# A two-layer D4-equivariant convolution kernel: five of nine tap products summed on TensorE in the second image, all nine in its last granule

## The diff under test

A table gives each granule its split: in image 0 four products go to TensorE and five to GpSimd as before; in image 1 five and four, so that GpSimd makes three additions; in the last granule TensorE sums all nine, GpSimd none, and VectorE's five closing additions are gone. The ring of four buffers for TensorE's products stays. In image 1 GpSimd issues the `sum_p` store of the granule before ahead of its first addition (before: after it), and the `acc` store after its first addition (before: after its third). VectorE makes image 1's nine products in one go; in image 0 it still holds the last two back until the next granule.

```diff
@@ -61,17 +61,19 @@
 
 
 
-D_TAPS, P_TAPS = (0, 1, 2, 3), (4, 5, 6, 7, 8)
-NP = len(P_TAPS)
+SPLITS = {4: ((0, 1, 2, 3), (4, 5, 6, 7, 8)), 5: ((0, 1, 2, 3, 4), (5, 6, 7, 8)), 9: (tuple(range(TAPS1)), ())}
+ON_PE = [4] * (GRANS * UNITS) + [5] * (GRANS * UNITS - 1) + [9]
+D_TAPS, P_TAPS = [SPLITS[n][0] for n in ON_PE], [SPLITS[n][1] for n in ON_PE]
+P_FIRST = [sum(len(p) for p in P_TAPS[:g]) for g in range(len(ON_PE) + 1)]
+A_FIRST = [sum(max(len(p) - 1, 0) for p in P_TAPS[:g]) for g in range(len(ON_PE) + 1)]
 P_RING = 3
 D_RING = 4
 RING_BANKS = 3
-P_LATE = (3, 4)
+P_LATE = 3
 HALF = 512
 WV_BANKS = 5
 ACC_RING, SUM_RING, COPY_RING = 2, 2, 4
-NADD = NP - 1
-OWN_AT, SUM_AT = 3, 1
+OWN_AT, SUM_AT = {4: 3, 5: 1}, {4: 1, 5: 0}
 
 IRR = 4
 CHUNKS, CPX = 8, 512
@@ -646,7 +648,7 @@
     tap_ready = sem("tap_ready")
     p_ready = sem("p_ready")
     p_added = sem("p_added")
-    d_ready, pe_spent, last_summed = sem("d_ready"), sem("pe_spent"), sem("last_summed")
+    d_ready, pe_spent = sem("d_ready"), sem("pe_spent")
     copied = [sem(f"copied{r}") for r in range(COPY_RING)]
     own_stored = [sem(f"own_stored{r}") for r in range(ACC_RING)]
     sum_stored = [sem(f"sum_stored{r}") for r in range(SUM_RING)]
@@ -664,9 +666,9 @@
     LAST_GRANULE = B * N_GRAN - 1
 
 
-    PRODUCTS = [(g, tap) for g in range(B * N_GRAN) for tap in D_TAPS]
+    PRODUCTS = [(g, tap) for g in range(B * N_GRAN) for tap in D_TAPS[g]]
     D_COUNT = {product: n + 1 for n, product in enumerate(PRODUCTS)}
-    SPENT = {product: n + 1 for n, product in enumerate((g, tap) for g, tap in PRODUCTS if tap != D_TAPS[-1])}
+    SPENT = {product: n + 1 for n, product in enumerate((g, tap) for g, tap in PRODUCTS if tap != D_TAPS[g][-1])}
 
 
     EARLY, LATE = (0, 1, 2), (3, 4)
@@ -776,18 +778,18 @@
 
     def p_done(i, n, j):
 
-        return p_ready, i * (NP * N_GRAN) + NP * n + j + 1
+        return p_ready, P_FIRST[i * N_GRAN + n] + j + 1
 
     def bank_done(i, n, b):
 
         g = i * N_GRAN + n
-        if b < 2:
+        if banks[b][-1] in D_TAPS[g]:
             return d_ready, D_COUNT[g, banks[b][-1]]
-        return p_done(i, n, P_TAPS.index(banks[b][-1]))
+        return p_done(i, n, P_TAPS[g].index(banks[b][-1]))
 
     def granule_done(i, n):
 
-        return p_done(i, n, NP - 1)
+        return p_done(i, n, len(P_TAPS[i * N_GRAN + n]) - 1)
 
     def halo_count(i, n):
 
@@ -856,9 +858,9 @@
         for r in range(COPY_RING):
             sp.wait_ge(copied[r], 64 * B * N_GRAN // COPY_RING)
         for r in range(ACC_RING):
-            sp.wait_ge(own_stored[r], 16 * len(range(r, LAST_GRANULE, ACC_RING)))
+            sp.wait_ge(own_stored[r], 16 * B * N_GRAN // ACC_RING)
         for r in range(SUM_RING):
-            sp.wait_ge(sum_stored[r], 16 * B * N_GRAN // SUM_RING)
+            sp.wait_ge(sum_stored[r], 16 * len(range(r, LAST_GRANULE, SUM_RING)))
 
     @block.tensor
     def _(pe):
@@ -956,16 +958,17 @@
         def sum_own(g):
 
             sums = [take(), take()]
-            for tap in D_TAPS:
+            for tap in D_TAPS[g]:
                 pe.wait_ge(d_ready, D_COUNT[g, tap])
                 for t, side, a in ((0, 0, 0), (1, 1, 0), (0, 1, 1), (1, 0, 1)):
                     rows = slice(H2 * t, H2 * t + H2)
                     mm = nc.tensor.matmul(ps[H2 * side:H2 * side + H2, sums[a], :], same[rows, rows],
                                           d_slot(g, tap)[rows, a * HALF:(a + 1) * HALF],
-                                          start=(tap == D_TAPS[0]), stop=(tap == D_TAPS[-1]), skip_group_check=True)
-                    if tap == D_TAPS[-1] and t == 1:
+                                          start=(tap == D_TAPS[g][0]), stop=(tap == D_TAPS[g][-1]),
+                                          skip_group_check=True)
+                    if tap == D_TAPS[g][-1] and t == 1:
                         mm.then_inc(mm_full, 1)
-                if tap != D_TAPS[-1]:
+                if tap != D_TAPS[g][-1]:
                     mm.then_inc(pe_spent, 1)
 
         def means(i):
@@ -1299,39 +1302,37 @@
 
             img, at = (i, n) if n >= 0 else (i - 1, n + N_GRAN)
             r = at % SUM_RING
-            pool.wait_ge(p_added, i * (NADD * N_GRAN) + NADD * (n + 1))
+            pool.wait_ge(p_added, A_FIRST[i * N_GRAN + n + 1])
             wait_apart(pool, pool_apart, own_stored[at % ACC_RING],
                        i * (16 * N_GRAN // ACC_RING) + 16 * (n // ACC_RING + 1))
             nc.gpsimd.dma_start(out[img, at], sum_p[:, r, :], accum_op=ALU.add).then_inc(sum_stored[r], 16)
 
         def period(i, more=True):
             for n in range(N_GRAN):
-                if i * N_GRAN + n == LAST_GRANULE:
+                g = i * N_GRAN + n
+                if g == LAST_GRANULE:
                     store_sum(i, n - 1)
+                    store_own(i, n)
                     break
                 total = sum_p[:, n % SUM_RING, :]
-                for j in range(1, NP):
-                    k = NADD * (i * N_GRAN + n) + j - 1
-
-                    pool.wait_ge(p_ready, i * (NP * N_GRAN) + NP * n + j + 1)
+                if SUM_AT[ON_PE[g]] == 0:
+                    store_sum(i, n - 1)
+                for j in range(1, len(P_TAPS[g])):
+                    k = A_FIRST[g] + j - 1
+
+                    pool.wait_ge(*p_done(i, n, j))
                     if k > 0:
                         pool.wait_ge(p_added, k)
                     nc.gpsimd.tensor_tensor(total, total, prod_p[:, k % P_RING, :], ALU.add).then_inc(p_added, 1)
-                    if j == SUM_AT and not first(i, n):
+                    if j == SUM_AT[ON_PE[g]] and not first(i, n):
                         store_sum(i, n - 1)
-                    if j == OWN_AT:
+                    if j == OWN_AT[ON_PE[g]]:
                         store_own(i, n)
                     if more and (n, j) == RSTD_AT:
                         t_rstd_of(i + 1)
 
         period(0)
         period(B - 1, more=False)
-
-        c = LAST_GRANULE % COPY_RING
-        wait_apart(pool, pool_apart, copied[c], 64 * (LAST_GRANULE // COPY_RING + 1))
-        pool.wait_ge(last_summed, NP)
-        nc.gpsimd.dma_start(out[B - 1, N_GRAN - 1], sum_p[:, LAST_GRANULE % SUM_RING, :], accum_op=ALU.add)\
-            .then_inc(sum_stored[LAST_GRANULE % SUM_RING], 16)
 
     @block.vector
     def _(dve):
@@ -1366,21 +1367,20 @@
 
         def pooled(i, n, j):
 
-            if j in (0, 2, 4):
-                tap_wait(i, n, banks_of(P_TAPS[j]))
+            g = i * N_GRAN + n
+            tap = P_TAPS[g][j]
+            if tap == banks[banks_of(tap)][0]:
+                tap_wait(i, n, banks_of(tap))
             if j == 0:
                 dst = sum_p[:, n % SUM_RING, :]
                 if not first(i, n - SUM_RING + 1):
                     dve.wait_ge(sum_stored[n % SUM_RING], i * (16 * N_GRAN // SUM_RING) + 16 * (n // SUM_RING))
             else:
-                k = NADD * (i * N_GRAN + n) + j - 1
+                k = A_FIRST[g] + j - 1
                 dst = prod_p[:, k % P_RING, :]
-                free = k - P_RING + 1
-                if free > NADD * LAST_GRANULE:
-                    dve.wait_ge(last_summed, free - NADD * LAST_GRANULE)
-                elif free > 0:
-                    dve.wait_ge(p_added, free)
-            product(n, P_TAPS[j], dst, n % GRANS * QM, QM).then_inc(p_ready, 1)
+                if k >= P_RING:
+                    dve.wait_ge(p_added, k - P_RING + 1)
+            product(n, tap, dst, n % GRANS * QM, QM).then_inc(p_ready, 1)
 
         def banks_of(tap):
             return tap // 2
@@ -1393,12 +1393,16 @@
             at = D_COUNT[g, tap] - 1
             if at >= D_RING:
                 user, last_tap = PRODUCTS[at - D_RING]
-                if last_tap != D_TAPS[-1]:
+                if last_tap != D_TAPS[user][-1]:
                     dve.wait_ge(pe_spent, SPENT[user, last_tap])
                 else:
                     dve.wait_ge(mm_full, own_end(user))
             product(n, tap, d_slot(g, tap), n % GRANS * QM, QM).then_inc(d_ready, 1)
 
+        def held(g):
+
+            return len(P_TAPS[g]) - P_LATE if ON_PE[g] == 4 else 0
+
         def granule(i, n, more, begin=False):
             u, g = n // GRANS, i * N_GRAN + n
 
@@ -1407,13 +1411,12 @@
                 dve.wait_ge(halo_ready, halo_count(i, n))
 
             if not begin:
-                for j in P_LATE:
-                    pooled(i, n - 1, j)
-            for tap in D_TAPS:
+                for j in range(len(P_TAPS[g - 1]) - held(g - 1), len(P_TAPS[g - 1])):
+                    pooled((g - 1) // N_GRAN, (g - 1) % N_GRAN, j)
+            for tap in D_TAPS[g]:
                 own_product(g, tap)
-            pooled(i, n, 0)
-            pooled(i, n, 1)
-            pooled(i, n, 2)
+            for j in range(len(P_TAPS[g]) - held(g)):
+                pooled(i, n, j)
             if more:
                 for unit in T_STATS_AT.get(n, ()):
```

(17 more changed lines are left out.)

## The program it belongs to

```python
def _L1_conv_ref(x, w_v, w1, gn_gamma, gn_beta, w2, b2):
    t = jax.nn.relu(group_norm(d4_1x1(x, w1), gn_gamma, gn_beta, cmid))
    tr = t.reshape(b, cmid, 8, h, w)
    wgt = jnp.einsum('oi,bighw->boghw', w2, tr) + b2[None, :, None, None, None]
    ...
    xv = d4_1x1(x, w_v)
    pats = unfold_patches(xv, k).reshape(b, G, gc, 8, k * k, h, w)
    out = (wv * pats).sum(axis=4)
    return out.reshape(b, G * gc * 8, h, w)

x = x + _L0_conv_ref(_gn(x), L0_conv_kernel)
x = x + _L1_conv_ref(_gn(x), ...)
```

## Where the time went without the edit

| | before |
|---|---|
| time, median of 3 runs | 721.77 us (719.11 to 723.1) |
| the profiled execution's own time | 719.47 us |
| span of the slowest core (core 5) / of all cores | 717.7 us / 708.0 to 717.7 us |
| mean granted TensorE clock, die 0 / die 1 | 0.926 / 0.927 |
| TensorE busy | 588.2 us (82%) |
| VectorE busy | 484.9 us (68%) |
| GpSimd busy | 461.8 us (64%) |
| ScalarE busy | 334.6 us (47%) |
| GpSimd's 124 additions | 312.1 us, 2517 ns each |
| VectorE's 288 products | 1216 to 1222 ns each |
| chain that ended last: acc stores' DMA / additions | 13% / 11% of the span |

### Profiler output for the unedited kernel

How to read it: one execution, slowest core, us unless ns; L and a number is a source line. 1 busy time by engine, 2 the same in 40 slices (tenths; PEclk the granted TensorE clock), 3 DMA queues, 4 the chain that set the end, 5 groups by cost and what they waited for, 6 DMA issues and landing times.

```text
span 717.7 us, 14224 instructions; the slowest of 8 cores (708.0 to 717.7 us)
## 1 busy us (share of the span) xinstructions
PE 588.2 (82%) x5712; PEld 221.6 (31%) x5712; DVE 484.9 (68%) x790; ACT 334.6 (47%) x570; POOL 461.8 (64%) x316
## 2 busy tenths in 40 slices
PE   0699999977999879979999999986977749659450
PEld 0233333333322224324334334322423214214110
DVE  3599999560101116774985985995888787887985
ACT  0132323323777566677665666655455334314210
POOL 0668888833000002776888896878797989888891
PEclk9999999987999989999999999999998978979776
DMA  8989997972323420678687787756576777777765
GB/s 250 319 200 260 270 245 167 203 146 64 104 74 118 118 89 2 147 165 186 106 162 164 145 155 158 141 100 100 104 136 108 120 139 117 127 124 114 140 90 82
DMA packets 115201, 103.27 MB, mean 144 GB/s; under 512 B 71360, under 2 KB 104640, under 8 KB 113088
## 3 DMA queue, kind: packets, MB, share of 16 engines
q1 hardware_dynamic: 106064, 69.34, 35.7%
q0 software_dynamic: 9072, 33.03, 31.7%
HBM read 52.55 MB, written 66.58 MB: 166 GB/s over the span
## 4 chain that ended last, share of the span: by engine, by line
PE 35%; DMA 16%; POOL 13%; ACT 6%; issue 5%; SPq 1%; POOLq 0%; ACTq 0%
DMA out<-acc 13%; POOL sum_p L1319 11%; PE ps L908 9%; PE ps L898 8%; PE ps L963 7%; PE ps L935 4%; PE ps L949 4%; DMA xr<-x 3%; PE ps L923 3%; POOL out L1305 2%; ACT acc L1175 2%; ACT t L1192 1%; ACT acc L1172 1%; SPq L157 1%; ACT xh L1079 0%
## 5 line engine op out<-in xcount | busy, mean ns | idle before, releaser
L1319 POOL TENSOR_TENSOR sum_p<-sum_p,prod_p 128x1024 f32<-128x1024 f32 x124 | 312.1, 2517 | 41.1 <-DVE prod_p L1357 29.6
L1357 DVE TENSOR_TENSOR prod_d<-ps,val 128x1024 f32<-128x1024 f32 x128 | 147.9, 1216 | 45.3 <-ACT ps L1184 28.9
L1357 DVE TENSOR_TENSOR prod_p<-ps,val 128x1024 f32<-128x1024 f32 x128 | 151.0, 1217 | 23.0 <-POOL sum_p L1319 22.6
L963 PE MATMUL ps<-prod_d,base 64*64 64x512 f32 x1024 | 133.8, 665 | 39.5 <-DVE prod_d L1357 34.3
L351 PE MATMUL ps<-x_in,bands 64*64 64x512 f32 x1024 | 120.2, 606 | 0.1
L908 PE MATMUL ps<-xh,wh 128*32 128x512 f32 x768 | 88.4, 595 | 4.0 <-ACT t L1100 1.7
L949 PE MATMUL ps<-t,w 128*32 128x256 f32 x1152 | 71.8, 408 | 22.6 <-DVE prod_d L1357 17.0
L1172 ACT ACTIVATE acc<-ps 128x512 f32<-128x512 f32 x32 | 19.1, 598 | 141.0 <-PE ps L963 141.0
L963 PEld LDWEIGHTS ps<-prod_d,base 64*64 64x64 f32 x1024 | 42.4, 148 | 123.7 <-issue 90.0
L313 ACT ACTIVATE x_out<-ps,norm_b 128x512 f32<-128x512 f32 x64 | 40.5, 684 | 81.9 <-PE ps L351 81.9
L1344 DVE BATCH_NORM_STATS2 six_t<-t 128x6 f32<-128x512 f32 x32 | 19.7, 680 | 87.0 <-ACT t L1100 87.0
(11 more groups left out here) (77 smaller groups left out, 552.9 us busy)
## 6 DMA issues: line engine op xcount, KB each, us to landing
x_in<-x SPq DMA_DIRECT2D x16, 1072.0 KB, 9.3
x<-x_out SPq DMA_DIRECT2D x32, 512.0 KB, 6.5
xr<-x SPq DMA_DIRECT2D x64, 256.0 KB, 4.2
out<-x SPq DMA_DIRECT2D x128, 128.0 KB, 5.3
out<-sum_p POOLq DMA_DIRECT2D x32, 512.0 KB, 6.1
out<-acc POOLq DMA_DIRECT2D x31, 512.0 KB, 6.2
w_src<-wsrc SPq DMA_DIRECT2D x1, 384.0 KB, 24.8
w<-w2t SPq DMA_DIRECT2D x1, 288.0 KB, 24.4
```

The source lines that it names most:

```text
L963: mm = nc.tensor.matmul(ps[H2 * side:H2 * side + H2, sums[a], :], same[rows, rows], d_slot(g, tap)[rows, a * HALF:(a + 1) * HALF], start=( ...
L1319: nc.gpsimd.tensor_tensor(total, total, prod_p[:, k % P_RING, :], ALU.add).then_inc(p_added, 1)
L1357: return nc.vector.tensor_tensor(dst.rearrange("p (m r w) -> p m r w", m=count, w=W), taps_of(tap).rearrange("p (m r w) -> p m r w", m=1, ...
```

## On the chip

Faster: a run takes 2.7% less time than it did.

| | before | after |
|---|---|---|
| time, median | 722.43 us (719.11 to 723.94, 4 runs) | 702.9 us (699.72 to 704.92, 4 runs) |
| span of the slowest core / of all cores | 717.7 / 708.0 to 717.7 us | 701.1 / 688.7 to 701.1 us |
| mean granted TensorE clock, die 0 / die 1 | 0.926 / 0.927 | 0.952 / 0.957 |

The ratio is 0.9728, 95% interval 0.9689 to 0.9767: faster by 2.7%, 19.5 us, against the forecast 25.

The account below looks back on a forecast made before the run. The prediction took GpSimd and its stores to bound image 1. Fourteen granules at 11.0 us in place of 12.64 save 23 us and the last granule 2, together 25: 721.8 to 697 us, range 688 to 709.

Parts of the forecast that it names:

- a serial loop on GpSimd: Image 1: store, 5.76 us DMA, 1.41 pass, 0.88 issue, two additions 5.15, about 13 us; after the change 10.65.
- The step that missed: the pace: Image 1: 11.0 us per granule in place of 12.64 over 14 granules, 23 us saved.
- VectorE's floor of 10.4: Image 1: VectorE still makes nine products per granule, four in 4.61 us, so at least 10.4 us.
- a stall where a unit changes: Image 1: late tap weights and values stand ahead of TensorE's sums, the ring holds four products; pace taken as 11.0.
- TensorE's mean load: Image 1: the fifth product adds at most 1.25 us to 8.37 per granule, 9.6 in all.
- a lower TensorE clock: Last granule: a lower clock may slow its nine sums, so only 2 us saved were counted.
- The strongest way not to gain: Image 1: TensorE alternates with VectorE's products; 9.6 us plus waits of 3 keep 12.6 per granule, time 720 us.
- The end: Last granule: 25.5 us from its first product to the end before, 21.7 afterwards, counted as 2 us saved.
- the prediction's sum of 21.7: Last granule: nine products 10.4, TensorE's last 1.3, ScalarE's copies about 2, last store 8, so 21.7 us.
- The named miss: Image 1: the same DMA traffic in a shorter time makes stores longer; pace ends near 11.6 us.

## Review

### Why the prediction was right, and where its steps missed

The prediction said 697 us in a range of 688 to 709, faster; measured were 702.9 against 722.43. The direction and the mechanism held, and the forecast gain of 25 us was too large by about a quarter.

*What bounded image 1.* The prediction read a serial loop on GpSimd: acc store, its DMA of 5.8 us, a pause, the `sum_p` store, two additions, the next acc store, with 12.64 us per granule on the profiled core. It holds, and it was a stack of two limits close to each other. Two kernels each made one half of the change in image 1, both with the new last granule. With the new order of stores but still four additions the kernel took 722.4 us (ratio to before 1.0019): GpSimd's four additions and two stores fill 12.1 us by themselves, and where a new unit of rows begins, 13.1 to 14.7, as the acc store then waits for TensorE's late sum. With three additions but the old order of stores it took 725.5 us (ratio 1.0059): with two additions between the stores the loop through the acc store's DMA stays at 12.9 us, whatever GpSimd is spared. The median pace stayed at 12.6 us per granule in both.

*The main cause.* The change gains because it does both at once: the split takes an addition of 2.5 us from GpSimd, and the order puts two of the three that are left under the acc store's DMA. GpSimd's loop then falls under VectorE's nine products, and an ordinary granule of image 1 takes 10.18 us, all of it VectorE. From a fixed point ahead of image 1 to the end the median core needed 224.6 us in place of 242.1. Of these 17.5 us the last granule brings 2.0, as measured with it alone changed (240.1); the other 15.5 belong to the pair, and neither half of it brings any (244.5 and 245.2). That GpSimd's own work was what held the new order back was shown by cutting its fourth addition to 32 columns there: 230.0 in place of 244.5. The split comes with VectorE making the nine products in one go; what that part is worth was not tested by itself.

The Trainium skill, "GPSIMD Engine Reference", section "Engine selection", says that an elementwise addition with two inputs is about twice as slow on GpSimd as on VectorE. This case agrees: 2507 to 2517 ns for an addition on GpSimd, against 3.87 us for three that VectorE made at the end of the kernel before, 1.29 each, and 1.22 and 1.23 us for two more.

*The step that missed: the pace.* The prediction took 11.0 us per granule over 14 granules, 23 us saved, with 0.6 us per granule above VectorE's floor of 10.4 for a stall where a unit changes. The floor was 10.2 and the stall was named rightly, but it was sized too small: of four granules two took 10.2 us, the one ahead of a change of unit 11.2 to 13.8 and the one after it 12.7 to 12.8, so that the median pace was 11.3 (11.5 on the slowest core), 1.1 above the floor. TensorE's mean load was not the miss: it was forecast at 9.6 us per granule and was busy 38.42 us in four granules of the slowest core, 9.6 each. But it is uneven, 7.3 us in one of them and 12.5 in another, and what counted was where its work stood. VectorE's fifth product needs the slot of the first in a ring of four, and TensorE reaches the first only after other work: in the one granule after the first bank of the next unit's tap weights, which it can compute only after VectorE's second product, and in the other after the last banks and the values. With four products no granule waits for its own sums. With eight slots these waits vanished, and the span from the fixed point fell from 224.6 to 218.1 us; with TensorE's sums put first it fell to 218.4.

*The clock in that stall.* The prediction weighed a lower TensorE clock for the last granule alone, but the clock counted ahead of the changes of unit. The 32 matmuls of the first bank took 1.87 us at a granted clock of 1.00 (2.4 GHz) and 3.57 at 0.50 (1.2 GHz); VectorE's wait was 0.90 us in the one case and 3.51 in the other, the granule 11.2 us and 13.8. With two granules of 10.2, one of 11.2 and one of 12.7 the pace would be 11.1 us, close to the 11.0 forecast (an estimate from these figures); most of the rest up to 11.3 to 11.5 goes with the lowered clock. What lowered it the rows do not show. The strongest way not to gain that the prediction named, TensorE holding a granule at 12.6 us, did come in one granule of four, the one after each change of unit, on every core and at full clock; there TensorE was busy for 12.52 of 12.70 us.

*The step that was left out: the entry into image 1.* In the first granule of image 1 VectorE waits 4.86 us ahead of its fifth product (slowest core), since TensorE first computes 10.9 us of tap weights and 2.8 us of values. Counted from the fixed point, the median core made the `sum_p` product of image 1's third granule after 62.5 us in place of 58.7; 1.1 us of that is the product that now comes earlier, and 2.7 us of the gain were given back. The prediction had no such term. With eight slots it was 59.7, so nothing was given back.

*The end.* 2 us were forecast for the last granule, and changed alone it brought 2.0. On the slowest core it takes 22.1 us from its first product to the end in place of 25.5; the prediction's sum of 21.7 was near, and TensorE, at a granted clock of 0.85, ended only 1.2 us after the last of the nine products. That the median gain was less than these 3.4 us is not explained by a run.

*The named miss.* The prediction said that it would most likely miss by longer stores in a shorter time, with a pace near 11.6. A pace of that size came, but not in that way: the acc stores of image 1 took 5.8 us from issue to landing (median) against 6.4 before, and VectorE waited for no store after 500 us. GpSimd's `sum_p` stores did wait for acc stores to land, 10.2 us in seven waits, but the chain that ended last runs through VectorE and TensorE. A right number does not show its cause.

The Trainium skill, "Perfetto Trace Analysis", section "Optimization Strategy", says that the same gap repeating on the engine that should be saturated can mean too few buffers for the next tile. Here it did in part: six waits of VectorE with 15.7 us in total went with eight slots, but less than half of that came back as time, as the late sum then held GpSimd's acc store (14.2 us of waits) and through it VectorE.

What stays open is how much of the last 0.7 us per granule, 10.9 against 10.2, would go if TensorE's tap weights were spread over the unit; that was not tried.

### What to carry to other kernels

A loop through an in-order engine and a DMA has two lengths: the engine's own work, with its issues and not its busy time alone, and the path from a store over its landing to the next store. When they lie close together, as 12.1 us (13.1 to 14.7 where units change) and 12.9 here, shortening one gains nothing, and only the change that does both shows what they are worth together. Count slots per round of work before giving an engine a fifth item for a ring of four: what stood harmlessly ahead in the consumer's order then lands on the producer, and it does so in the rounds where the consumer has extra work.

### What the runs showed of the hardware that was not expected

GpSimd needs more than its busy time: with nothing else to wait for, the loop of four additions and two stores took 12.1 us, where the 11.05 us that it was busy per granule before had led me to expect 11.3 to 11.7. It was busy 11.2 us of the 12.1, and 0.6 us stands idle ahead of a store that waits for the addition just before it. TensorE's granted clock was not the limit in the last granule, where nine sums kept up with VectorE's nine products in 10.26 us. It was part of the limit ahead of a change of unit: the same granule took 11.2 us on a core where the clock was 1.00 throughout and 13.8 on one where it was 0.75 on average and 0.50 during the 32 matmuls that VectorE's fifth product waited behind. The mean granted clock of die 0 over the whole kernel was 0.952 in place of 0.926.
